# Audio tower block: norm roots as powers on GpSimd, projections in plain fp32 on two row tiles

## The chip, the cores and the metric

The kernel runs on one core of one Trainium2 chip. The metric is device time in microseconds (us) of one execution; lower is better. The profile comes from one execution that the hardware profiler recorded. Engine names in the rows: PE is TensorE (PEld its weight loads), DVE is VectorE, ACT is ScalarE, POOL is GpSimd, SP is SyncE, which issues DMAs.

## What is computed

The input x is 64 x 64 x 256 (batch, feature, time). All arithmetic is fp32, D is 64 throughout.

```python
# 1. softmax pooling: windows of 8 time steps -> h[64, 32, 64]
scores  = einsum('bwkf,of->bwko', xp, w) + b
pooled  = sum(xp * softmax(scores, axis=2), axis=2)
# 2. attention on layernorm(h): 16 query heads, one key/value head
q, k, v = heads(ln(h) @ wq.T), split(ln(h) @ wkv.T)
q, k    = rmsnorm(rope(q), q_norm_w), rmsnorm(rope(k), k_norm_w)
h       = h + (softmax(mask(q @ k.T / 8)) @ v) @ wo.T
# 3. mixture of 8 experts, top 2, on tokens t = layernorm(h)
rw, re  = top_k(softmax(t @ router.T), 2);  rw /= rw.sum()
out     = h + t + sum_e combine[e] * (gelu(t @ w1[e] + b1[e]) @ w2[e] + b2[e])
```

There are four kinds of norms, and each needs 1/sqrt(mean square + eps): the layernorm ahead of attention (called ln1), the one ahead of the experts (ln2), the rms norm of the keys, and that of the queries.

## The kernel before

The 2048 tokens (64 batches x 32 windows) go through in four quarters q of 512 tokens, and each quarter in four tiles of 128. Five engines run their own programs, each in an order that is written out by hand; `pe_order()` (line 97) lists TensorE's jobs and the PSUM region of each, and the lists of calls at the ends of the other blocks (lines 407, 640, 1088) are the orders of POOL, ACT and DVE. Engines wait on semaphores; an engine runs its list strictly in order, so whatever stands behind a waiting instruction waits too.

TensorE's jobs, by the names used below: `score` (scores of the pooling, one per half of x), `wb` (pooling weights spread to rows, eight of them), `hT` (transpose of h), `xT` (transpose of the normed tokens), `A` (query projection, four calls per quarter, line 1295), `kv` (key/value projection, line 1285), `D` (rotation of the queries by position, four calls of eight matmuls per quarter, line 1332), `KT` (keys transposed), `ss`, `ssT` (square sums of the queries, and their transpose), `S` and `PV` (attention, one per tile), `OP` (output projection), `yT`, `x2T` (transposes around ln2), `lg` (router logits, line 1403), `cT`, `cb` (gates spread to rows), `L1`, `L2` (experts, line 1419), `zT` (transpose of the result). `FILLERS` (line 55) puts matmuls on zeros ahead of some jobs.

The inverse roots are computed on DVE by `rsqrt` (line 807): a first guess from the bits of the number, then two refining steps, eight small instructions, each of which waits for the one before (`link`). With the instruction that divides by 64 and adds eps ahead of it that makes nine. `ln1` (line 922), `ln2` (line 1016), `keys` (line 937) and `query_scales` (line 966) call it; `keys(1)` and `keys(2)` carry ln1 of the next quarter through the same chain, so there are ten chains on 4 or 8 columns and four (the queries) on 64 columns.

The projections that follow a norm (`A`, `kv`, `lg`, `L1`) run in the format fp32r, and split each operand in a high and a low part to keep the accuracy. ACT copies the transposed tokens from PSUM to all 128 rows of `xs` (`xs_hi`, `xs2_hi`), DVE then replaces rows 64 to 127 by what the rounding lost (`xs_lo` line 931, `xs2_lo` line 1026). The weights stand in two parts as well (`wqT`, `wkvT`, `routerT`, `w1s`): ACT copies the high part (`wq_hi`, `small_hi`), POOL computes the low part (`lo_part` line 363, `expert_weights`). An `A` call is then four matmuls of 128 rows x 512 columns.

After the transposed scores of a tile (`by_query`) DVE takes the row maximum (`row_max`), POOL subtracts it (`less_max`) and multiplies by the inverse norms of the queries (`scale`, line 325, which waits for `query_scales`), ACT takes the exponential, DVE sums and inverts (`sums`), POOL multiplies (`normalise`), DVE transposes back (`by_key`), and TensorE runs `PV`.

Of the kernel before, what the change touches and what calls it, by code (L numbers as in the profile page):

```python
# [96 lines left out]
def pe_order():  # L97

    p0, p1, p2, b4, b5 = "P0", "P1", "P2", "B4", "B5"
    return [  # L100
        (("score", 0), b4), (("wb", 0, 0), p1), (("wb", 0, 1), p2), (("hT", 0), b4), (("wb", 0, 2), p2),
        (("score", 1), b5), (("wb", 0, 3), p0), (("xT", 0), b4), (("A", 0, 0), p1), (("A", 0, 1), p2), (("hT", 1), b4),
        (("A", 0, 2), p0), (("kv", 0), b5), (("A", 0, 3), p1), (("wb", 1, 0), p2), (("D", 0, 0), p1), (("D", 0, 1), p0),
        (("D", 0, 2), p2), (("ss", 0), b5), (("xT", 1), b4), (("wb", 1, 1), p1), (("wb", 1, 2), p0), (("KT", 0), b5),
        (("ssT", 0), b4), (("A", 1, 0), p2), (("D", 0, 3), p1), (("kv", 1), b5), (("wb", 1, 3), p2), (("S", 0), p0),
        (("A", 1, 1), p1), (("S", 1), p2), (("hT", 2), b4), (("S", 2), p1), (("A", 1, 2), p0), (("A", 1, 3), p2),
        (("S", 3), p1), (("D", 1, 0), p0), (("D", 1, 1), p2), (("D", 1, 2), p0), (("KT", 1), b5), (("D", 1, 3), p1),
        (("ss", 1), b4), (("S", 4), p2), (("PV", 0), p0), (("ssT", 1), b5), (("PV", 1), p2), (("S", 5), p1),
        (("PV", 2), p0), (("PV", 3), p2), (("xT", 2), b4), (("hT", 3), b5), (("OP", 0), p2), (("A", 2, 0), p1),
        (("yT", 0), b4), (("A", 2, 1), p2), (("kv", 2), b4), (("A", 2, 2), p1), (("S", 6), p0), (("A", 2, 3), p2),  # L110
        (("x2T", 0), b4), (("S", 7), p1), (("D", 2, 0), p2), (("lg", 0), b4), (("D", 2, 1), p1), (("D", 2, 2), p2),
        (("PV", 4), p1), (("D", 2, 3), p0), (("KT", 2), b4), (("L1", 0, 0), p2), (("L1", 0, 1), p0), (("S", 8), p1),
        (("ss", 2), b4), (("PV", 5), p2), (("ssT", 2), b4), (("S", 9), p0), (("cT", 0), b5), (("PV", 6), p2),
        (("PV", 7), p1), (("xT", 3), b4), (("S", 10), p2), (("OP", 1), p1), (("A", 3, 0), p0), (("cb", 0, 0), p2),
        (("yT", 1), b5), (("cb", 0, 1), p1), (("A", 3, 1), p0), (("A", 3, 2), p2), (("kv", 3), b4), (("S", 11), p1),
        (("A", 3, 3), p0), (("L2", 0), b5), (("x2T", 1), b4), (("PV", 8), p0), (("D", 3, 0), p2), (("lg", 1), b5),
        (("D", 3, 1), p0), (("D", 3, 2), p1), (("PV", 9), p2), (("D", 3, 3), p0), (("KT", 3), b4), (("ss", 3), b5),
        (("S", 12), p1), (("S", 13), p2), (("PV", 10), p1), (("ssT", 3), b4), (("PV", 11), p0), (("zT", 0), b4),
        (("S", 14), p1), (("OP", 2), p2), (("S", 15), p0), (("yT", 2), b5), (("L1", 1, 0), p1), (("cT", 1), b4),
        (("L1", 1, 1), p0), (("cb", 1, 0), p2), (("cb", 1, 1), p1), (("x2T", 2), b4), (("PV", 12), p0), (("L2", 1), b5),  # L120
        (("PV", 13), p1), (("PV", 14), p2), (("PV", 15), p1), (("lg", 2), b5), (("OP", 3), p1), (("yT", 3), b4),
        (("cT", 2), b4), (("L1", 2, 0), p1), (("cb", 2, 0), p2), (("x2T", 3), b5), (("L1", 2, 1), p0), (("zT", 1), b4),
        (("lg", 3), b5), (("cb", 2, 1), p1), (("L2", 2), b4), (("L1", 3, 0), p2), (("zT", 2), b5), (("L1", 3, 1), p0),
        (("cT", 3), b4), (("cb", 3, 0), p1), (("cb", 3, 1), p2), (("L2", 3), b5), (("zT", 3), b4),
    ]
# [1366 lines left out]
```

## Time and profile before

| | us |
|---|---|
| median of 2 runs (208.82 to 209.6) | 209.21 |
| the profiled execution | 204.26 |
| its span, first to last instruction | 202.4 |
| PE busy / DVE busy / ACT busy / POOL busy | 175.1 / 159.1 / 119.0 / 82.1 |
| TensorE's mean granted clock | 0.983 of full |

Busy time counts instructions that an engine runs; a matmul's record reaches from its start to the end of its pipeline, so records overlap, and the pitch of back-to-back jobs is read from their starts. The profiled execution lies 1.86 us above its span, the median of the runs 4.95 us above the profiled execution.

### The profile page before, as it was taken

The page shows a single profiled execution, that of the slowest core. Times are in us where ns is not written, and L with a number is a line of the kernel's source. Part 1 is how long each engine was busy: PE and PEld are TensorE (multiplying, and loading weights), DVE is VectorE, ACT ScalarE, POOL GpSimd, SP SyncE. Part 2 cuts the span into 40 slices and gives each one's busy share as a digit, 9 for nine tenths or more (in the row PEclk, how much of TensorE's full clock was granted, in tenths as well). Part 3 has the DMA queues.
Part 4 walks back from the last instruction along what each step waited for, and adds up shares of the span by engine and source line. Part 5 has one row for each costly group of instructions (what it writes and reads, how often), then busy time and mean ns, then how long its engine had stood idle before and what let it go on. Part 6 is the DMA issues. An engine that isn't in the chain of part 4 may idle for free.

```text
span 202.4 us, 4535 instructions
## 1 busy us (share of the span) xinstructions
PE 175.1 (87%) x1746; PEld 118.7 (59%) x1746; DVE 159.1 (79%) x411; ACT 119.0 (59%) x174; POOL 82.1 (41%) x94
## 2 busy tenths in 40 slices
PE   7489996679898899998799999999999698976963
PEld 4145553479684793475687558668836443745631
DVE  2027776898899998878998998999897997677851
ACT  2000206636677886669859787978843766247460
POOL 1000418680069478783760469394049263000000
PEclk9999999969999999999999999999999969999999
DMA  4869997000000000000000000000000000000000
GB/s 129 258 202 240 368 348 132 0 2 3 0 3 0 5 0 3 0 5 0 5 0 0 3 3 0 0 0 5 5 0 20 10 0 0 3 0 0 31 26 26
DMA packets 7318, 9.28 MB, mean 46 GB/s; under 512 B 1921, under 2 KB 6657, under 8 KB 7169
## 3 DMA queue, kind: packets, MB, share of 16 engines
q1 hardware_dynamic: 6464, 7.81, 13.1%
q10 hardware_dynamic: 832, 1.19, 2.2%
q8 instruction: 14, 0.23, 0.5%
q14 instruction: 8, 0.06, 0.1%
HBM read 8.47 MB, written 0.52 MB: 44 GB/s over the span
## 4 chain that ended last, share of the span: by engine, by line
PE 37%; DVE 33%; issue 10%; ACT 7%; DMA 5%; POOL 4%; SPq 1%; DVEq 0%; ACTq 0%; POOLq 0%
PE ps_P L1340 7%; PE ps_P L1383 7%; PE ps_P L1371 5%; DMA x_sb<-x 5%; DVE x_sb L1080 4%; PE ps_B L1236 3%; PE ps_B L1249 2%; DVE row_stat L996 2%; ACT q_sb L490 2%; POOL sq_sb L330 2%; DVE probT L1005 2%; DVE sq_sb L985 2%; PE ps_P L1304 2%; PE ps_B L1392 2%; PE ps_P L1260 1%
## 5 line engine op out<-in xcount | busy, mean ns | idle before, releaser
L490 ACT ACTIVATE q_sb<-ps_P 128x1024 f32<-128x1024 f32 x32 | 32.4, 1026 | 10.2 <-PE ps_P L1371 6.8
L1340 PEld LDWEIGHTS ps_P<-q_sb,rot_sb 128*128 128x128 f32 x256 | 30.9, 200 | 4.9 <-issue 4.9
L1340 PE MATMUL ps_P<-q_sb,rot_sb 128*128 128x128 f32 x256 | 32.6, 287 | 1.0 <-ACT q_sb L490 1.0
L337 POOL TENSOR_TENSOR sq_sb<-sq_sb,row_stat 128x512 f32<-128x512 f32 x16 | 16.7, 1048 | 18.7 <-DVE row_stat L997 18.7
L490 ACT ACTIVATE qr_sb<-ps_P 128x1024 f32<-128x1024 f32 x16 | 16.4, 1023 | 10.5 <-PE ps_P L1340 10.5
L322 POOL TENSOR_TENSOR sq_sb<-sq_sb,row_stat 128x512 f32<-128x512 f32 x16 | 16.8, 1048 | 12.2 <-DVE row_stat L991 12.2
L330 POOL TENSOR_TENSOR sq_sb<-sq_sb,rq 128x512 f32<-128x512 f32 x16 | 17.6, 1104 | 6.7 <-DVE rq L817 6.2
L1304 PE MATMUL ps_P<-xs,wqT 128*128 128x512 f32 x64 | 18.0, 411 | 1.9 <-DVE xs L935 1.8
L1371 PE MATMUL ps_P<-probT,x_sb 64*128 64x512 f32 x64 | 18.5, 660 | 1.1 <-DVE sq_sb L985 0.6
L1383 PE MATMUL ps_P<-q_sb,woT 64*64 64x256 f32 x256 | 14.7, 379 | 0.4 <-ACT q_sb L490 0.2
L1304 PEld LDWEIGHTS ps_P<-xs,wqT 128*128 128x128 f32 x64 | 11.1, 188 | 6.5 <-issue 2.5
L577 ACT ACTIVATE sq_sb<-sq_sb 128x512 f32<-128x512 f32 x16 | 10.1, 629 | 7.9 <-POOL sq_sb L330 7.9
L1383 PEld LDWEIGHTS ps_P<-q_sb,woT 64*64 64x64 f32 x256 | 10.7, 133 | 3.9 <-ACT q_sb L490 1.6
L1236 PE MATMUL ps_B<-zeros 128*64 128x256 f32 x42 | 11.9, 435 | 1.2 <-POOL zeros L392 1.2
L1005 DVE STREAM_TRANSPOSE probT<-sq_sb 128x512 f32<-128x512 f32 x16 | 11.0, 690 | 1.9 <-POOL sq_sb L337 1.8
L1080 DVE TENSOR_TENSOR x_sb<-ps_P,x_sb 128x1024 f32<-128x1024 f32 x8 | 9.6, 1212 | 2.9 <-PE ps_P L1436 2.9
L996 DVE TENSOR_REDUCE row_stat<-sq_sb 128x16 f32<-128x512 f32 x16 | 10.6, 661 | 1.3 <-ACT sq_sb L577 1.2
L490 ACT ACTIVATE xs<-ps_B 128x512 fp32r<-128x512 f32 x8 | 6.6, 822 | 8.4 <-PE ps_B L1282 7.2
L985 DVE STREAM_TRANSPOSE sq_sb<-ps_P 128x512 f32<-128x512 f32 x16 | 11.0, 689 | 0.1
L1249 PE MATMUL ps_B<-x_sb,wz 128*32 128x256 f32 x64 | 7.9, 383 | 3.4 <-DMA x_sb<-x 3.4
L991 DVE TENSOR_REDUCE row_stat<-sq_sb 128x16 f32<-128x512 f32 x16 | 10.6, 663 | 0.2
L880 DVE TENSOR_TENSOR prod<-ps_P,x_sb 128x1024 f32<-128x1024 f32 x8 | 9.8, 1222 | 1.1 <-PE ps_P L1260 0.9
(154 smaller groups left out, 351.6 us busy)
## 6 DMA issues: line engine op xcount, KB each, us to landing
x_sb<-x SPq DMA_DIRECT2D x4, 512.0 KB, 8.0
x_sb<-x SPq DMA_DIRECT2D x2, 1024.0 KB, 10.9
rot_sb<-rot SPq DMA_DIRECT2D x1, 2048.0 KB, 12.3
cst<-const ACTq DMA_DIRECT2D x1, 565.0 KB, 4.1
qr_sb<-wq_t ACTq DMA_DIRECT2D x2, 256.0 KB, 6.3
woT<-wo_t SPq DMA_DIRECT2D x2, 256.0 KB, 11.8
out<-prod SPq DMA_DIRECT2D x4, 128.0 KB, 1.9
qr_sb<-w_t SPq DMA_DIRECT2D x2, 128.0 KB, 11.8
```

The lines of the kernel that those rows point to most:

```text
L322: nc.gpsimd.tensor_tensor(r, r, row_stat[:, n % PROB_RING, 0, :].unsqueeze(2).to_broadcast([P, H, W]), ALU.subtract).then_inc(S["less_max" ...
L330: nc.gpsimd.tensor_tensor(r, r, rq[:, n, :].unsqueeze(2).to_broadcast([P, H, W]), ALU.mult).then_inc(S["logits_ready"], 1)
L337: nc.gpsimd.tensor_tensor(r, r, row_stat[:, n % PROB_RING, 2, :].unsqueeze(2).to_broadcast([P, H, W]), ALU.mult).then_inc(S["prob_ready"], 1)
L490: return nc.scalar.activation(o, i, ACT.Copy)
L985: nc.vector.transpose(prob[:, n % PROB_RING, :, :].rearrange("p (g a) s -> p g (a s)", g=2), t[:, :].rearrange("p (g n) -> p g n", g=2)[:, ...
L1005: nc.vector.transpose(probT[:, n % 2, :], flat_rows(n)).then_inc(S["prob_moved"], 1)
L1080: tt(h, t[:, :].rearrange("p (a n) -> p a n", a=2), h, ALU.mult).then_inc(is_freed("cb", s, i), 1)
L1236: mm(o[0:64, 0:256], zeros[:, 0:64], zeros[:, :], start=True, stop=True)
L1304: ins = mm(o[:, 512 * a:512 * a + 512], wqT[:, part, P * p:P * p + P], xs[:, q % 2, :], start=part == 0, stop=part == 1)
L1340: i = mm(o[:, P * t:P * t + P], rot_sb[:, 8 * k + t, :], q_sb[:, q % 2, 8 * k + t, :, :].rearrange("p a b -> p (a b)"), start=True, stop=True)
L1371: i = mm(o[:, 512 * s:512 * s + 512], values_sb[r, q % 2, T, :], probT[r, n % 2, :], start=True, stop=True)
L1383: i = mm(o[64 * h2:64 * h2 + 64, 512 * bb:512 * bb + 256], woT[r, h, :], o_sb[r, q % 2, h, :], start=a == 0, stop=a == NPAIR - 1)
```

## The change

Four things are done. The inverse root of a norm is two POOL instructions (`inverse_root`): scale by 1/64 and add eps, then raise to the power -0.5 from a tile of exponents. DVE's part of each norm is cut in two, one function ahead of the power and one behind it (`ln1_begin`, `ln1_end`, and so on), with a semaphore each way. The projections run in plain fp32: `A` and `L1` as pairs of matmuls on 64 rows each, rows 0 to 63 and rows 64 to 127, `kv` and `lg` on rows 0 to 63; the low parts, the copies of weights and the steps that made them go, and weights are loaded straight to where they are used. The orders of all engines are written anew, with other PSUM regions. `FILLERS` stays as it is.

```diff
-        wqT = sb("wqT", [P, 2, H * D], F32R)
-        wkvT = sb("wkvT", [P, 2, P], F32R)
+        wqT = sb("wqT", [P, H * D])
+        wkvT = sb("wkvT", [D, P])
...
+            def inverse_root(o, sums, eps, n):
+                link(nc.gpsimd.tensor_scalar(sums, sums, 1.0 / D, eps, ALU.mult, ALU.add))
+                return nc.gpsimd.tensor_tensor(o, sums, exponent[:, 0:n], ALU.pow)
+            def ln1_root(q):
+                pool.wait_ge(S["exponents"], 1)
+                pool.wait_ge(S["ln1_spread"], q + 1)
+                inverse_root(inverse[:, q, :], spread[:, q, :], EPS_LN, NT).then_inc(S["ln1_inverse"], 1)
+            def query_root(q):
+                wait_freed(pool, "ssT", q)
+                y, v = (b[:, NT * q:NT * q + NT, :].rearrange("p n h -> p (n h)") for b in (rq, rq_means))
+                inverse_root(y, v, EPS_RMS, NT * H).then_inc(S["scales"], 1)
...
-            def lo_part(parts, raw_w):
-                nc.gpsimd.tensor_tensor(parts[:, 1, :], raw_w, parts[:, 0, :].bitcast(F32), ALU.subtract)\
-            def expert_weights():
...
             def xs_by_batch(q):
-                wait_freed(act, "xT", q)
+                t = wait_filled(act, "xT", q)
+                act.wait_ge(S["xs_in"], q + 1)
                 if q:
                     wait_filled(act, "kv", q - 1)
-                copy(xs_b[:, :].rearrange("p (b t) -> p b t", t=W), batch_major(xs[:, q % 2, :]).bitcast(F32))\
+                copy(xs_b[:, :], t[0:D, :]).then_inc(is_freed("xT", q), 1)
...
-            def wq_hi():
-            def small_hi():
...
-            def rsqrt(y, v, t):
-                link(ts(y.bitcast(I32), v.bitcast(I32), -0.5, float(RSQRT_MAGIC), ALU.mult, ALU.add))
-                link(tt(t, y, y, ALU.mult))
-                link(tt(t, t, v, ALU.mult))
-                link(stt(out=t, in0=t, scalar=-10.0 / 3.0, in1=t, op0=ALU.add, op1=ALU.mult))
-                link(stt(out=y, in0=t, scalar=5.0, in1=y, op0=ALU.add, op1=ALU.mult))
-                link(tt(t, y, y, ALU.mult))
-                link(stt(out=t, in0=t, scalar=-0.5 * c ** 3, in1=v, op0=ALU.mult, op1=ALU.mult))
-                return stt(out=y, in0=t, scalar=1.5 * c, in1=y, op0=ALU.add, op1=ALU.mult)
...
+            def ln1_begin(q):
+                wait_freed(dve, "hT", q)
+                link(centred(h_sb[:, NT * q:NT * q + NT, :], 0))
+                square_sums(0, spread[:, q, :]).then_inc(S["ln1_spread"], 1)
+            def ln1_end(q):
+                dve.wait_ge(S["ln1_inverse"], q + 1)
...
+                normalised(ln_sb[:, q % 2, :, :, :], 0, inverse[:, q, :]).then_inc(S["ln_ready"], 1)
+            def keys_begin(q):
+                dve.wait_ge(S["keys_rotated"], q + 1)
+                red(spread[:, 2 * Q + q, :], key_tmp[:, :, :], AX, ALU.add).then_inc(S["key_spread"], 1)
+            def keys_end(q):
+                dve.wait_ge(S["key_inverse"], q + 1)
...
+            def query_means(q):
                 t = wait_filled(dve, "ssT", q)
+                nc.vector.tensor_copy(rq_means[:, NT * q:NT * q + NT, :], t[:, 0:P].rearrange("p (n h) -> p n h", n=NT)[:, :, 0:H])\
                     .then_inc(is_freed("ssT", q), 1)
-                rsqrt(y, v, tmp).then_inc(S["scales"], 1)
...
-            def xs_lo(q):
-                t = wait_filled(dve, "xT", q)
-                dve.wait_ge(S["xs_hi"], q + 1)
-                o = batch_major(xs[64:128, q % 2, :])
-                tt(o, t[64:128, :].rearrange("p (b t) -> p b t", t=W), o.bitcast(F32), ALU.subtract).then_inc(is_freed("xT", q), 1)
-            def xs2_lo(s):
...
             def kv(q):
...
-                    for part in range(2):
-                        i = mm(o[:, P * T:P * T + P], x_, wkvT[:, part, :], start=part == 0, stop=part == 1)
+                    i = mm(o[:, P * T:P * T + P], xs_b[:, P * T:P * T + P], wkvT[:, :], start=True, stop=True)
             def A(q, i):
...
-                    p = 2 * i + a
-                    for part in range(2):
-                        ins = mm(o[:, 512 * a:512 * a + 512], wqT[:, part, P * p:P * p + P], xs[:, q % 2, :],
-                                 start=part == 0, stop=part == 1)
+                    p, r = 2 * i + a, slice(64 * a, 64 * a + 64)
+                    ins = mm(o[:, 512 * a:512 * a + 512], wqT[r, P * p:P * p + P], xs[r, q % 2, :], start=True, stop=True)
...
-        (("A", 0, 2), p0), (("kv", 0), b5), (("A", 0, 3), p1), (("wb", 1, 0), p2), (("D", 0, 0), p1), (("D", 0, 1), p0),
+        (("A", 0, 2), p1), (("A", 0, 3), p2), (("kv", 0), b5), (("D", 0, 0), p0), (("wb", 1, 0), p1), (("xT", 1), b4),
```

`ln2` and `L1`, `lg` change in the same manner as `ln1` and `A`, `kv`. The new order shows at three places.

On DVE, the first ln1 and what follows it. Before: `ktmp` holds the centred tokens, `stat` the sums and the root, `ln_sb` the normed tokens, `prod` the product of x and its pooling weights.

```order
L900 TENSOR_REDUCE stat<-ktmp 128x4
L905 TENSOR_SCALAR stat<-stat 128x4
L809 TENSOR_SCALAR stat<-stat 128x4
L810 TENSOR_TENSOR stat<-stat 128x4
L811 TENSOR_TENSOR stat<-stat 128x4
L812 SCALAR_TENSOR_TENSOR stat<-stat 128x4
L813 SCALAR_TENSOR_TENSOR stat<-stat 128x4
L815 TENSOR_TENSOR stat<-stat 128x4
L816 SCALAR_TENSOR_TENSOR stat<-stat 128x4
L817 SCALAR_TENSOR_TENSOR stat<-stat 128x4
L913 TENSOR_TENSOR ln_sb<-ktmp,stat 128x512
L832 SCALAR_TENSOR_TENSOR key_gain<-norm_w 128x64
```

The same place of DVE's program now, with `sqd` the squares and `spread` and `inverse` what goes to POOL and comes back:

```order
L884 TENSOR_REDUCE stat<-h_sb 128x4
L885 SCALAR_TENSOR_TENSOR ktmp<-stat,h_sb 128x256
L889 TENSOR_TENSOR sqd<-ktmp 128x256
L890 TENSOR_REDUCE spread<-sqd 128x4
L896 TENSOR_TENSOR ln_sb<-ktmp,inverse 128x512
L824 SCALAR_TENSOR_TENSOR key_gain<-norm_w 128x64
L872 TENSOR_TENSOR prod<-ps_P,x_sb 128x1024 x2
L879 TENSOR_REDUCE pooledT<-prod 128x128
```

The nine instructions between the sum of squares and the normed tokens are gone, and nothing stands in their place; the `xs_lo` that stood between the two products of line 880 is gone too.

On TensorE, from the third projection call of the first quarter on. Before:

```order
L1304 MATMUL ps_P<-xs,wqT 128x512 x4
L1292 MATMUL ps_B<-wkvT,xs_b 128x128 x8
L1304 MATMUL ps_P<-xs,wqT 128x512 x4
L1260 MATMUL ps_P<-pool_ws,row_sel 128x256 x4
L1340 MATMUL ps_P<-q_sb,rot_sb 128x128 x24
```

And now:

```order
L1267 MATMUL ps_P<-xs,wqT 128x512 x4
L1256 MATMUL ps_B<-wkvT,xs_b 128x128 x4
L1302 MATMUL ps_P<-q_sb,rot_sb 128x128 x8
L1226 MATMUL ps_P<-pool_ws,row_sel 128x256 x4
L1248 MATMUL ps_B<-cst,ln_sb 128x128 x4
L1302 MATMUL ps_P<-q_sb,rot_sb 128x128 x8
L1267 MATMUL ps_P<-xs,wqT 128x512 x2
```

The first `D` call stands ahead of the `wb` call of x's second half now, and `xT` and an `A` call of the second quarter stand between the `D` calls of the first. An `A` call is two matmuls in place of four.

On POOL, the first tiles of attention (`row_stat` holds the row maxima, `rq` the inverse norms of the queries). Before:

```order
L322 TENSOR_TENSOR sq_sb<-sq_sb,row_stat 128x512 x2
L330 TENSOR_TENSOR sq_sb<-sq_sb,rq 128x512 x2
L322 TENSOR_TENSOR sq_sb<-sq_sb,row_stat 128x512
L330 TENSOR_TENSOR sq_sb<-sq_sb,rq 128x512
L337 TENSOR_TENSOR sq_sb<-sq_sb,row_stat 128x512
```

And now, with the queries' power behind the first subtraction and ln1 of the third quarter behind the third:

```order
L323 TENSOR_TENSOR sq_sb<-sq_sb,row_stat 128x512
L350 TENSOR_SCALAR rq_means<-rq_means 128x64
L351 TENSOR_TENSOR rq<-rq_means,exponent 128x64
L323 TENSOR_TENSOR sq_sb<-sq_sb,row_stat 128x512
L331 TENSOR_TENSOR sq_sb<-sq_sb,rq 128x512 x2
L323 TENSOR_TENSOR sq_sb<-sq_sb,row_stat 128x512
L350 TENSOR_SCALAR spread<-spread 128x4
L351 TENSOR_TENSOR inverse<-spread,exponent 128x4
L331 TENSOR_TENSOR sq_sb<-sq_sb,rq 128x512
```

Two powers have moved in between the steps that each tile of attention makes on POOL.

## Rows read from the trace of the kernel before

**Rows 1.** The page: busy time of each engine; shares of the chain that ended last

```profile
PE 175.1 (87%) x1746; PEld 118.7 (59%) x1746; DVE 159.1 (79%) x411; ACT 119.0 (59%) x174; POOL 82.1 (41%) x94
...
PE 37%; DVE 33%; issue 10%; ACT 7%; DMA 5%; POOL 4%; SPq 1%; DVEq 0%; ACTq 0%; POOLq 0%
```

**Rows 2.** Four stretches: width, busy us (and instructions) of PE, PEld, DVE, ACT, POOL, clock

```profile
0.00:42.40 42.40, 32.81 (x176) 18.89 (x176) 24.03 (x43) 12.14 (x19) 12.71 (x21) 1.00 0.69 200
42.40:101.00 58.60, 53.49 (x646) 40.78 (x646) 52.71 (x123) 42.35 (x62) 33.75 (x39) 0.97 0.01 2
101.00:161.00 60.00, 57.41 (x711) 40.40 (x710) 53.74 (x161) 43.60 (x63) 30.45 (x30) 1.00 0.01 4
161.00:202.40 41.40, 31.44 (x216) 18.61 (x216) 28.66 (x87) 20.95 (x31) 5.16 (x5) 0.96 0.03 10
```

**Rows 3.** DVE in order of time, the refining chain of ln1(0): start us, us, instruction

```profile
25.71 0.17 DVE L905 TENSOR_SCALAR stat<-stat 128x4 f32<-128x4 f32 x1
...
27.30 0.16 DVE L817 SCALAR_TENSOR_TENSOR stat<-stat 128x4 f32<-128x4 f32 x1
27.49 0.69 DVE L913 TENSOR_TENSOR ln_sb<-ktmp,stat 128x512 f32<-128x512 f32 x1
```

**Rows 4.** DVE in order of time, the refining chain of the first quarter's queries

```profile
58.28 0.19 DVE L809 TENSOR_SCALAR rq<-x_sb 128x64 int32<-128x64 int32 x1
...
60.06 0.44 DVE L817 SCALAR_TENSOR_TENSOR rq<-x_sb,rq 128x64 f32<-128x64 f32 x1
60.43 1.21 DVE L880 TENSOR_TENSOR prod<-ps_P,x_sb 128x1024 f32<-128x1024 f32 x1
```

**Rows 5.** Groups by line: busy us, mean ns; idle of DVE before, and its releaser

```profile
L935 DVE TENSOR_TENSOR xs<-ps_B,xs 64x512 fp32r<-64x512 f32 x4 | 4.2, 1055 | 3.1 <-ACT xs L490 3.0
...
L1030 DVE TENSOR_TENSOR xs<-ps_B,xs 64x512 fp32r<-64x512 f32 x4 | 2.8, 694 | 1.1 <-ACT xs L490 1.0
```

**Rows 6.** Groups by line, POOL's low parts of the small weights

```profile
L364 POOL TENSOR_TENSOR wkvT<-qr_sb,wkvT 128x128 fp32r<-128x128 f32 x1 | 0.5, 457 | 0.0
...
L364 POOL TENSOR_TENSOR routerT<-qr_sb,routerT 128x8 fp32r<-128x8 f32 x1 | 0.2, 208 | 0.0
```

**Rows 7.** PE in order of time: a PV call between D calls; two A calls and kv

```profile
104.83 1.13 PE L1371 MATMUL ps_P<-probT,x_sb 64*128 64x512 f32 x4
105.89 2.05 PE L1340 MATMUL ps_P<-q_sb,rot_sb 128*128 128x128 f32 x16
...
125.71 2.03 PE L1304 MATMUL ps_P<-xs,wqT 128*128 128x512 f32 x8
127.58 1.00 PE L1292 MATMUL ps_B<-wkvT,xs_b 128*128 128x128 f32 x8
```

**Rows 8.** PE in order of time, from the second score to the D calls; brackets: idle, releaser

```profile
23.83 3.65 PE L1249 MATMUL ps_B<-x_sb,wz 128*32 128x256 f32 x32
...
30.09 0.66 PE L1282 MATMUL ps_B<-cst,ln_sb 128*128 128x128 f32 x4
...
33.14 2.10 PE L1304 MATMUL ps_P<-xs,wqT 128*128 128x512 f32 x8 [1.82 <-DVE xs L935]
...
41.41 0.71 PE L1260 MATMUL ps_P<-pool_ws,row_sel 128*128 128x256 f32 x4 [2.47 <-DVE pool_ws L868]
42.44 7.16 PE L1340 MATMUL ps_P<-q_sb,rot_sb 128*128 128x128 f32 x48 [0.33 <-ACT q_sb L490]
...
66.85 5.60 PE L1340 MATMUL ps_P<-q_sb,rot_sb 128*128 128x128 f32 x48 [0.65 <-ACT q_sb L490]
```

**Rows 9.** PE and DVE in order of time, the last quarter

```profile
163.63 1.89 PE L1371 MATMUL ps_P<-probT,x_sb 64*128 64x512 f32 x4
...
181.03 0.17 DVE L905 TENSOR_SCALAR stat<-stat 128x4 f32<-128x4 f32 x1
...
182.81 0.69 DVE L913 TENSOR_TENSOR ln_sb<-ktmp,stat 128x512 f32<-128x512 f32 x1
...
184.98 0.69 DVE L1030 TENSOR_TENSOR xs<-ps_B,xs 64x512 fp32r<-64x512 f32 x1 [1.02 <-ACT xs L490]
```

More of the change, by code:

```diff
@@ L106, in pe_order @@
[L106 to L110, printed above, removed]
@@ L121, in pe_order @@
[L121 to L124, printed above, removed]
+        (("score", 0), b5), (("wb", 0, 0), p1), (("wb", 0, 1), p0), (("wb", 0, 2), p2), (("hT", 0), b4),
@@ L458, in _ @@
             normalise(11)
+            query_root(3)
             less_max(12)
@@ L1128, in _ @@
             by_query(5)
-            query_scales(1)
+            query_means(1)
             row_max(5)
-            xs_lo(2)
+            by_query(6)
             sums(4)
+            row_max(6)
+            sums(5)
+            expert_selectors()
             y_add(0)
-            ln2(0)
+            ln2_begin(0)
+            keys_begin(2)
+            ln2_end(0)
+            keys_end(2)
+            ln1_begin(3)
             by_key(4)
-            sums(5)
-            by_query(6)
             by_query(7)
-            row_max(6)
@@ L1140, in _ @@
-            xs2_lo(0)
+            row_max(7)
             by_key(5)
-            row_max(7)
             router(0)
-            keys(2)
             first_choice(0)
             second_choice(0)
+            ln1_end(3)
             sums(6)
+            by_query(8)
             sums(7)
-            by_query(8)
+            by_query(9)
             by_key(6)
+            query_means(2)
             row_max(8)
             by_key(7)
-            query_scales(2)
-            by_query(9)
             row_max(9)
-            xs_lo(3)
@@ L1199, in _ @@
             by_key(15)
-            xs2_lo(2)
+            ln2_end(2)
+            finish(0)
             router(2)
+            gate_hidden(1, 0)
             first_choice(2)
@@ L1204, in _ @@
             y_add(3)
-            ln2(3)
-            xs2_lo(3)
+            gate_hidden(1, 1)
+            ln2_begin(3)
+            ln2_end(3)
             gate_hidden(2, 0)
+            finish(1)
             router(3)
-            finish(1)
             gate_hidden(2, 1)
@@ L1406, in lg @@
                 for T in range(NT):
-                    for part in range(2):
-                        i = mm(o[:, E * T:E * T + E], xs[:, (s + 1) % 2, P * T:P * T + P], routerT[:, part, :],
-                               start=part == 0, stop=part == 1)
+                    i = mm(o[:, E * T:E * T + E], xs[0:D, (s + 1) % 2, P * T:P * T + P], routerT[:, :], start=True, stop=True)
                 done(i, "lg", s)
```

470 lines of the change are left out of this document (218 added, 252 removed).

## The prediction

> **What bounds the kernel now.** I read the page first: PE is busy 87% and DVE 79% of the span, and the chain that ended last lies 37% on PE and 33% on DVE [rows 1]. Two engines share the bound, so next I cut the span into stretches [rows 2]. In the head (to 42.4) PE is busy 32.8 of 42.4 us: it waits for x and then for DVE. In the two middle stretches PE is busy 53.5 of 58.6 and 57.4 of 60.0, DVE 52.7 and 53.7, while ACT stands at 42 to 44 and POOL at 30 to 34. The reader is to see that the middle is limited by PE and DVE at once, and that between 101 and 161 PE has only 2.6 us to give. In the end (from 161) no engine is full, PE 31.4 of 41.4: there the chain of the last quarter decides.
>
> Then I read DVE in order of time. A refining chain of ln1 begins at 25.71 and the next work begins at 27.49: 1.78 us for nine instructions of 0.17 us or less, each waiting for the one before [rows 3]. The queries' chain lasts from 58.28 to 60.43, 2.15 us [rows 4]. Last, the PE timeline of the head [rows 8] shows two waits for DVE: 1.82 ahead of the first A call, released by `xs_lo`, and 2.47 ahead of the first `wb` call of x's second half, released by DVE's softmax.
>
> **The change part by part: DVE.** Ten short chains at 1.78 make 17.8 us, four long ones at 2.15 make 8.6 [rows 3, 4]. `xs_lo` and `xs2_lo` make 4.2 + 2.8 = 7.0, and DVE idled 3.1 + 1.1 ahead of them [rows 5]. The four copies of `query_means` come in; by the first steps of the chains on 64 columns they cost 0.2 each [rows 4], 0.8 in all. DVE sheds 17.8 + 8.6 + 7.0 - 0.8 = 32.6 of its 159.1 us. In the middle it sheds seven short chains, four long ones, three `xs_lo`, two `xs2_lo`: 12.5 + 8.6 + 3.2 + 1.4 - 0.8 = 24.9 of 106.5, so its share there falls from 90% to 69%. DVE stops being a bound, and what is late next is PE.
>
> **POOL.** It sheds the low parts, all in the head. It gains sixteen pairs of a scaling and a power. The trace shows no power. From below, a pair on 4 columns costs two small POOL instructions, 2 x 0.21, and on 64 columns 2 x 0.32 by the slope from 8 to 128 columns [rows 6]. From above, a power as eight POOL steps, as many as the chain has, makes 8 x 0.21 = 1.7 and 8 x 0.32 = 2.6, plus the scaling. I take 0.9 for 4 columns, hand-overs in it, and 1.6 for 64: nearer to the low row, since it is one instruction. Sixteen pairs add 12 x 0.9 + 4 x 1.6 = 17.2 us to POOL, which is idle 118.6 - 64.2 = 54.4 us of the middle [rows 2]. That idle time hides them; if it did not, the queries' power would hold what stands behind it on POOL, the subtraction of the second tile, the first two `scale` steps and, through them, ACT's exponentials and PV. DVE waits 0.9 behind `ln1_end` and the like where nothing is placed between begin and end, as at the first and last norm. There the handover still takes half of what the chain did.
>
> **TensorE.** An A or L1 call goes from four fp32r matmuls on 128 rows to two fp32 ones on 64 rows each. Two A calls start at 125.71 and the next job at 127.58, a pitch of 0.935. A PV call has just the new form, two 64-row fp32 matmuls of 512 columns (four records), and takes 105.89 - 104.83 = 1.06 between D calls [rows 7]. That the two tiles run side by side follows from D: 48 records of 128 columns in 5.60 [rows 8] are 0.117 each, so 512 columns would be 0.47 and four in a row 1.87, not 1.06. So 24 calls cost between nothing and 24 x 0.125 = 3.0 more. I take 0.8, because the calls often come in twos and the difference belongs to the change of form at their edges. `kv` and `lg` replace eight matmuls by four that count as eight records, at D's 0.117 per record 0.93, against kv's 1.00 [rows 7]: nothing.
>
> The trace shows a call between jobs of another form at 1.06 against a pitch of 0.935 [rows 7]. The Trainium skill, TensorEngine Tiling, Key Properties, says that a change of the tiling mode drains TensorE; the 0.125 agrees with a short drain, and a full one is the third rival below.
>
> **Head.** What stands ahead of `xT(0)` on PE stays, with the second score in it (23.83, 3.65 long), so `xT(0)` starts at about 30 as before [rows 8]. `xs_lo` (1.06) and its handover leave the path to A(0,0): 1.2 of the 1.82. The handover to POOL for ln1(0) is hidden behind PE's score and fillers. The 2.47 goes, since D(0,0) stands ahead of `wb(1,0)` now and fills it. The first 48 D records took 7.16 against 5.60 for 48 later ones [rows 8]; the granted clock is 0.97 in that stretch [rows 2] and the slow records follow the wait. I take half of the 1.56 back. Head: 1.2 + 2.5 + 0.8 = 4.5.
>
> **Middle.** PE's idle time is 5.1 + 2.6 = 7.7 [rows 2]. The lower end is no gain (the waits are PE's own, for PSUM regions that ACT frees), the upper end all of it. DVE falls to 69%, so most waits for it go, but in-order engines leave some: I take 60%, 4.6.
>
> **End.** On the last chain ln2(3) runs from 181.03 to 182.81; 0.9 for POOL's pair instead saves 0.9. `xs2_lo(3)` (0.69 and a handover) saves 0.8 [rows 9]. ln2(2) and `xs2_lo(2)` stand in DVE's queue ahead of the last tiles' steps and delay PV, whose call at 163.63 took 1.89 against 1.13 at full clock [rows 7, 9]. I take 1.6 for both together. End: 3.3.
>
> **Sum.** 4.5 + 4.6 + 3.3 - 0.8 = 11.6 against the profiled execution's 204.26: 192.7. The median of the runs stands 2.4% above that execution (209.21 / 204.26), so I scale: 209.21 - 11.9 = 197.3.
>
> **The rivals.** *All of PE's waiting goes.* Head 1.8 + 2.5 + 1.6, middle 7.7, half of the 10.0 idle in the end: 18.6, and 190.2 on the runs' scale. For it: DVE loses a fifth of its work. Against: the tail's chain is only shortened in two places.
>
> *PE keeps its waits.* If the middle's idle time is due to PSUM regions and ACT, only 1.2 in the head and 1.7 in the end come, less 0.8: 207.1. For it: PE is at 96% between 101 and 161, and a busy PE may hide the same stalls in other places. Against: two of the head's waits carry DVE's name.
>
> *A full drain at every change of form.* A call then costs its record's length, 1.13, in place of the pitch of 0.935 [rows 7]: 24 x 0.2 = 4.7 in place of 0.8, so 7.7 saved, 201.3.
>
> *The power is slow: slower than before.* The place is `query_root` on POOL, behind the first subtraction and ahead of the second and of `scale` in each quarter. The chain it replaces took 2.15, so up to there it costs nothing. Beyond that each us holds the first tiles of four quarters: 4 us per us. It decides from 4 x (p - 2.15) > 11.6 + 4.2, p = 6.1 us for 64 columns; at p = 10 the sum is 31.4 - 11.6 = 19.8 worse, 229.5. For it: no row shows a power, and a routine of many steps per element is possible. Against: it would need twenty times the 0.32 of a plain instruction.
>
> *The row tiles do not run side by side.* The change then doesn't do what it says: each call grows by 0.9, 24 x 0.9 = 21.6 in place of 0.8, 9.2 worse, 218.6. PV's pitch speaks against it.
>
> **How the numbers follow.** Forecast 0.60, all waiting goes 0.14, full drain 0.06, PE keeps its waits 0.12, slow power 0.06, no side by side 0.02. Faster by over 2%, which is about what a measurement of this kernel can tell from no change (under 205.0), gets the first three: 0.80. Within 2%: 0.12. Slower: 0.08. The range is 189 to 206: it takes in the second case at 190.2 and the drain, and leaves out the power's tail and most of the case at 207.
>
> **What would show it.** Right: the first A call starts near 32 and the first D call before 40; DVE is busy 125 to 130 us in all; POOL's power takes under 1 us on 4 columns and under 2.5 on 64; A calls keep a pitch of 0.94 to 1.06; PE's idle time in the middle falls to about 3 us. Wrong: POOL's `scale` waiting behind a power, DVE idle between begin and end for more than 1.5 us again and again, A calls at 1.8, or PE as busy as before over a middle of the same length.

## The result and the profile after

| | before | after |
|---|---|---|
| median of the runs, us | 207.61 (10 runs, 203.22 to 209.6) | 238.49 (11 runs, 237.94 to 239.68) |
| ratio after to before, 95% interval | | 1.1714 (1.1669 to 1.176) |
| the profiled execution, its span, us | 204.26, 202.4 | 239.53, 237.7 |

The kernel is 17% slower; 197.3 us had been forecast, in a range of 189 to 206. (The ratio is formed from undisturbed runs alone; the medians over all runs stand at 1.149.)

The page of the kernel after, first the busy times, then the chain that ended last by engine:

```profile
PE 187.4 (79%) x1746; PEld 113.9 (48%) x1746; DVE 130.2 (55%) x279; ACT 114.2 (48%) x171; POOL 134.7 (57%) x122
...
POOL 38%; PE 27%; DVE 19%; issue 8%; ACT 3%; DMA 3%; POOLq 1%; SPq 0%; DVEq 0%; ACTq 0%
```

Against [rows 1], DVE lost 28.9 us of work, close to what was forecast, and POOL won 52.6 where 17.2 less the low parts had been expected. POOL's share of the chain went from 4% to 38%. PE has 237.7 - 187.4 = 50.3 us without work where it had 27.3, and, though it has the same 1746 matmul records, 12.3 us more of work; together, 23.0 + 12.3, that is the growth of the span, 35.3.

The groups by line name the cause. The columns are: busy us, mean ns of one, then the engine's idle time ahead of them and its releasers. Line 350 scales and adds eps, line 351 is the power, line 331 is `scale`:

```profile
L351 POOL TENSOR_TENSOR rq<-rq_means,exponent 128x64 f32<-128x64 f32 x4 | 42.2, 10552 | 0.3
L331 POOL TENSOR_TENSOR sq_sb<-sq_sb,rq 128x512 f32<-128x512 f32 x16 | 16.6, 1046 | 0.5
L351 POOL TENSOR_TENSOR inverse<-spread,exponent 128x4 f32<-128x4 f32 x12 | 12.4, 1030 | 1.0
L350 POOL TENSOR_SCALAR spread<-spread 128x4 f32<-128x4 f32 x12 | 2.8, 235 | 57.2 <-DVE spread L890 52.9 <-DVE spread L917 4.0
```

A power on 64 columns takes 10.55 us, one on 4 columns 1.03. A plain product over 512 columns (line 331) takes 1.05: 64 columns of powers cost ten times 512 columns of products. The four powers lie within 10.55 to 10.56 us, though what the other engines do beside them differs, so nothing speaks for an outside cause of their length. All four stand whole on the chain that ended last (start us, us, engine, line):

```profile
66.03 10.55 POOL rq L351
95.12 10.57 POOL rq L351
135.65 10.56 POOL rq L351
174.13 10.55 POOL rq L351
```

Where POOL's ten microseconds go is seen in order of time (start us, us; in brackets the idle time before and its releaser), here in the first quarter of attention:

```profile
65.70 0.25 POOL L350 TENSOR_SCALAR rq_means<-rq_means 128x64 f32<-128x64 f32 x1 [2.50 <-DVE rq_means L932]
...
65.94 0.44 PE L1240 MATMUL ps_B<-cst,pooledT 128*128 128x128 f32 x2
66.03 10.55 POOL L351 TENSOR_TENSOR rq<-rq_means,exponent 128x64 f32<-128x64 f32 x1
...
66.22 5.52 PE L1302 MATMUL ps_P<-q_sb,rot_sb 128*128 128x128 f32 x48
...
68.20 0.42 DVE L890 TENSOR_REDUCE spread<-sqd 128x4 f32<-128x256 f32 x1
76.54 1.05 POOL L323 TENSOR_TENSOR sq_sb<-sq_sb,row_stat 128x512 f32<-128x512 f32 x1
77.55 2.05 POOL L331 TENSOR_TENSOR sq_sb<-sq_sb,rq 128x512 f32<-128x512 f32 x2
78.63 0.63 ACT L594 ACTIVATE sq_sb<-sq_sb 128x512 f32<-128x512 f32 x1 [11.31 <-POOL sq_sb L331]
```

ACT stands from 67.3 on, since its next instruction is the exponential of a tile that `scale` has not delivered; its copies of the D results are queued behind that. DVE has nothing from 68.6 on. PE runs its D calls till 71.7 and then waits for those copies. All three hang on one instruction of POOL. The waits of the whole execution (us in total, times, longest) say the same:

```profile
ACT sq_sb L594 <- POOL sq_sb L331: 48.5, 10, 11.9
DVE row_stat L953 <- ACT sq_sb L594: 35.3, 7, 12.3
```

In the kernel before, the same two waits (there on lines 577 and 996) were 7.9 and 1.2 us. Last, TensorE's clock. The first stretch lies ahead of the first power; then a stretch that holds a power and one behind it take turns (columns as in [rows 2]):

```profile
42.40:60.00 17.60, 14.62 (x167) 10.53 (x166) 10.88 (x12) 11.74 (x20) 13.52 (x18) 1.00 0.01 2
60.00:80.00 20.00, 11.08 (x131) 7.54 (x131) 7.91 (x14) 5.28 (x10) 15.26 (x7) 0.78 0.01 2
80.00:92.00 12.00, 11.37 (x147) 7.87 (x149) 9.08 (x16) 9.09 (x14) 11.01 (x12) 0.79 0.01 2
92.00:108.00 16.00, 7.07 (x104) 3.96 (x102) 2.08 (x5) 3.67 (x7) 15.61 (x9) 0.81 0.00 1
108.00:130.00 22.00, 20.86 (x210) 15.24 (x218) 17.24 (x47) 15.91 (x25) 13.61 (x17) 0.83 0.00 1
130.00:148.00 18.00, 14.50 (x197) 6.49 (x181) 7.98 (x15) 9.75 (x13) 16.33 (x7) 1.00 0.01 2
148.00:172.00 24.00, 21.17 (x198) 15.28 (x198) 15.95 (x44) 18.70 (x30) 15.37 (x20) 0.86 0.01 2
172.00:190.00 18.00, 8.23 (x115) 3.42 (x111) 7.36 (x13) 4.20 (x6) 16.91 (x9) 0.74 0.00 1
```

PE works 7 to 14.5 us of each power's stretch, and from the first power on the granted clock is 0.74 to 0.86 in six of the seven stretches: part of the work runs at the lower of its two levels, 1.2 GHz in place of 2.4. A job of 16 D records shows both, one from the head and one after the first power:

```profile
38.90 2.02 PE L1302 MATMUL ps_P<-q_sb,rot_sb 128*128 128x128 f32 x16 [0.49 <-ACT q_sb L510]
...
80.31 3.75 PE L1302 MATMUL ps_P<-q_sb,rot_sb 128*128 128x128 f32 x16 [8.57 <-ACT qr_sb L510]
```

2.02 us, and 3.75 behind a wait of 8.57, at a granted clock of 0.50 from 80.3 to 84.1. With the same 1746 records on both sides, that is where PE's additional busy time comes from.

### The profile page after: what moved, and what is told of

It is laid out like the page before. It is cut to its first block, busy times and chain, and to the rows that moved or that the text cites. A ratio compares the mean times of both kernels' runs of the same rounds, so it can differ in the third digit from the quotient of the medians.

```text
span 237.7 us, 4426 instructions
## 1 busy us (share of the span) xinstructions
PE 187.4 (79%) x1746; PEld 113.9 (48%) x1746; DVE 130.2 (55%) x279; ACT 114.2 (48%) x171; POOL 134.7 (57%) x122
## 4 chain that ended last, share of the span: by engine, by line
POOL 38%; PE 27%; DVE 19%; issue 8%; ACT 3%; DMA 3%; POOLq 1%; SPq 0%; DVEq 0%; ACTq 0%
POOL rq L351 18%; PE ps_P L1345 4%; POOL inverse L351 4%; PE ps_B L1215 3%; DMA x_sb<-x 3%; POOL sq_sb L331 3%; PE ps_P L1302 3%; POOL sq_sb L338 3%; PE ps_B L1202 2%; POOL sq_sb L323 2%; DVE x_sb L1039 2%; PE ps_B L1354 2%; POOL sq_sb L345 2%; DVE ln_sb L896 2%; PE ps_P L1333 1%
## 5 line engine op out<-in xcount | busy, mean ns | idle before, releaser
L351 POOL TENSOR_TENSOR rq<-rq_means,exponent 128x64 f32<-128x64 f32 x4 | 42.2, 10552 | 0.3
L350 POOL TENSOR_SCALAR spread<-spread 128x4 f32<-128x4 f32 x12 | 2.8, 235 | 57.2 <-DVE spread L890 52.9
L953 DVE TENSOR_REDUCE row_stat<-sq_sb 128x16 f32<-128x512 f32 x16 | 10.8, 676 | 35.3 <-ACT sq_sb L594 35.3
L1345 PE MATMUL ps_P<-q_sb,woT 64*64 64x256 f32 x256 | 17.5, 431 | 9.8 <-ACT q_sb L510 9.8
L1267 PE MATMUL ps_P<-xs,wqT 64*128 64x512 f32 x64 | 21.4, 775 | 1.1 <-ACT xs L510 0.7
L1354 PE MATMUL ps_B<-cst,x_sb 128*128 128x64 f32 x32 | 6.1, 354 | 15.7 <-ACT x_sb L510 15.7
L331 POOL TENSOR_TENSOR sq_sb<-sq_sb,rq 128x512 f32<-128x512 f32 x16 | 16.6, 1046 | 0.5
L1354 PEld LDWEIGHTS ps_B<-cst,x_sb 128*128 128x128 f32 x32 | 5.5, 259 | 18.9 <-ACT x_sb L510 17.4
L1202 PE MATMUL ps_B<-zeros 128*64 128x256 f32 x42 | 12.7, 458 | 1.2 <-POOL zeros L411 1.2
L351 POOL TENSOR_TENSOR inverse<-spread,exponent 128x4 f32<-128x4 f32 x12 | 12.4, 1030 | 1.0
```

The lines of the kernel that those rows point to most:

```text
L331: nc.gpsimd.tensor_tensor(r, r, rq[:, n, :].unsqueeze(2).to_broadcast([P, H, W]), ALU.mult).then_inc(S["logits_ready"], 1)
L351: return nc.gpsimd.tensor_tensor(o, sums, exponent[:, 0:n], ALU.pow)
L1202: mm(o[0:64, 0:256], zeros[:, 0:64], zeros[:, :], start=True, stop=True)
L1267: ins = mm(o[:, 512 * a:512 * a + 512], wqT[r, P * p:P * p + P], xs[r, q % 2, :], start=True, stop=True)
L1345: i = mm(o[64 * h2:64 * h2 + 64, 512 * bb:512 * bb + 256], woT[r, h, :], o_sb[r, q % 2, h, :], start=a == 0, stop=a == NPAIR - 1)
L1354: i = mm(o[:, D * n:D * n + D], y_sb[:, P * n:P * n + P], cst[:, C_SUM2:C_SELC], start=True, stop=True)
```

## The experiments

Each ratio is against runs of the kernel before on the same chip. Medians of the kernel before differ by up to 2% from round to round, so a difference of medians is firm only within a round: runs 1 to 4 are of one round, 5 to 8 of a second, 9 and 10 of one each, and after was measured apart. "After" is the changed kernel, "burst" the stretch of a quarter in which its first tiles wait for POOL.

**1. The queries' power undone.** After, with the refining chain of the queries on DVE again; all else stays, the other twelve powers too.

```diff
-                nc.vector.tensor_copy(rq_means[:, NT * q:NT * q + NT, :], t[...])
+                ts(v, tv, 1.0 / D, EPS_RMS, ALU.mult, ALU.add).then_inc(is_freed("ssT", q), 1)
+                wait_freed(dve, "ssT", q)
+                rsqrt(y, v, tmp).then_inc(S["scales"], 1)
...
-            query_root(0)
             less_max(1)
             scale(0)
```

> The changed kernel with one part undone: the inverse roots of the queries are computed by the refining chain on DVE again, at the place of query_means; the eight small instructions that go back to DVE take 2.15 us a quarter. Theory A (the loss is the queries' power, 10.55 us in POOL's queue four times): the span falls from 237.7 by 4 x 10.5 = 42, less what the DVE chain adds where it waits, to 194 to 200, and POOL busy falls from 134.7 to about 92. Rival B (the small powers, the handovers and the new order cost too): the span stays above 208.

Measured: 204.07 us (203.19 to 206.12), ratio 0.9818 (0.9745 to 0.989). Putting the four powers back into chains takes off 238.49 - 204.07 = 34.4 us by the medians. The span, 201.5, lies between the two theories, nearer to A: the powers of the queries explain the slowdown, and what is left of the change is a small gain of 1.8%, not the 11.6 us of the sum. TensorE's clock is back at 0.982.

**2. and 3. A cheap instruction in the power's place.** In the first the queries' power, in the second all sixteen powers are replaced by a product of the sums with themselves. The norms are then not inverse roots; the instructions' places, waits and sizes are those of after.

```diff
-                return nc.gpsimd.tensor_tensor(o, sums, exponent[:, 0:n], ALU.pow)
+                return nc.gpsimd.tensor_tensor(o, sums, sums, ALU.mult)
```

> The changed kernel with the power of the queries' 64 columns replaced by a plain product of the same shape, so the scaling of the scores is not the reference's. Theory A: that instruction takes 0.3 in place of 10.55, and the span falls to what the forecast had for a cheap power, 190 to 198. Rival B: above 208.

> The changed kernel with all sixteen powers replaced by plain products of the same shapes, so no norm is the reference's. Theory A: the twelve small powers (1.03 each, of which a product leaves 0.2) lie beside other work, so the span is within 4 us of the run that replaces only the four large ones. Rival C (the round trip over POOL is on the path at every norm): 12 x 0.8, some 8 to 10 us below that run.

Measured: 196.39 us (ratio 0.9413, 0.9378 to 0.9448) and 191.7 us (0.9181, 0.9135 to 0.9226). With 64 columns at the price of a plain instruction the kernel takes about what was forecast, 197.3. The page of the first:

```profile
PE 173.8 (89%) x1746; PEld 106.3 (55%) x1746; DVE 130.7 (67%) x279; ACT 114.5 (59%) x171; POOL 94.1 (48%) x122
```

PE's busy time is back at 173.8 at a granted clock of 1.000, with as many records as after's 187.4. POOL has 40.6 us less than in after, and the span is 237.7 - 194.5 = 43.2 shorter: each us of the power costs about a us of the kernel. The twelve small powers cost 4.7 us by the medians and 4.3 by the spans (190.2 in the second run), a little above theory A's 4 and half of rival C's 8 to 10. One of them, ln1(0), in order of time, POOL and DVE alone, first in after and then with the product (run 3):

```profile
27.04 0.19 POOL L350 TENSOR_SCALAR spread<-spread 128x4 f32<-128x4 f32 x1 [25.76 <-DVE spread L890]
27.32 1.02 POOL L351 TENSOR_TENSOR inverse<-spread,exponent 128x4 f32<-128x4 f32 x1
28.37 0.69 DVE L896 TENSOR_TENSOR ln_sb<-ktmp,inverse 128x512 f32<-128x512 f32 x1 [1.53 <-POOL inverse L351]
```

```profile
26.85 0.19 POOL L350 TENSOR_SCALAR spread<-spread 128x4 f32<-128x4 f32 x1 [25.55 <-DVE spread L890]
27.13 0.20 POOL L351 TENSOR_TENSOR inverse<-spread 128x4 f32<-128x4 f32 x1
27.36 0.69 DVE L896 TENSOR_TENSOR ln_sb<-ktmp,inverse 128x512 f32<-128x512 f32 x1 [0.71 <-POOL inverse L351]
```

**4. The power in pieces.** After, with the 64 columns cut in four, each piece directly ahead of the `scale` of its own tile, so that the first tile waits for 16 columns only.

```diff
-            query_root(0)
             less_max(1)
+            query_root(0)
             scale(0)
+            query_root(1)
             scale(1)
```

> The changed kernel with each queries' power cut in four pieces of 16 columns, each directly ahead of the scale step of its tile; by the two shapes seen, 1.03 at 4 columns and 10.55 at 64, a piece takes 0.4 + 16 x 0.159 = 2.9 us. If the loss is latency ahead of the first tile, that tile waits 2.9 in place of 10.55 and the later pieces lie in POOL's idle time: span 210 to 218. If the loss is POOL's time in the bursts, which is the same 42 us, the span stays at 230 to 240.

Measured: one run, 245.66 us, its span 243.9: no better than after, and 4 us above the window for POOL's time too. POOL's groups show 16 pieces:

```profile
L351 POOL TENSOR_TENSOR rq<-rq_means,exponent 128x16 f32<-128x16 f32 x16 | 47.1, 2946 | 1.3
```

1.03, 2.95 and 10.55 us for 4, 16 and 64 columns lie on one line, 0.39 + 0.159 us per column: cutting saves nothing of the total and adds the constant part twelve times over, 47.1 - 42.2 = 4.9 us, about what the window was missed by. ACT still waits 47.2 us for `scale`. By this one run it is POOL's time within the burst that counts, not how late its first result is.

**5. The power alone in the kernel before.** Before, with the queries' chain replaced by the two POOL instructions, ahead of `scale(4q)`; no other part of the change.

```diff
-                rsqrt(y, v, tmp).then_inc(S["scales"], 1)
...
+                link(nc.gpsimd.tensor_scalar(v, v, 1.0 / D, EPS_RMS, ALU.mult, ALU.add))
+                nc.gpsimd.tensor_tensor(y, v, exponent[:, :], ALU.pow).then_inc(S["scales"], 1)
```

> The kernel before with one part of the change alone: the queries' inverse roots as a power on POOL, directly ahead of the first scale step of each quarter; DVE only copies the means. Theory A: a power of 10.55 us takes the place of a chain of about 2.4, so each quarter's attention starts 8 us later and nothing else in that order can fill it: 25 to 34 us above the kernel before. Rival D (the old order has enough other work for PE meanwhile, and the loss is the new order's): under 15 above.

Measured: 244.92 us, ratio 1.2 (1.1899 to 1.2102), by that ratio some 41 us more than before. Rival D is out: the new order and the fp32 projections are not needed for the loss. It is larger than theory A's 25 to 34, too. Its clock, 0.898, with PE busy 185.3 us against 175.1, fits a second cost beside the waits; no run separates the two.

**6. The plain fp32 projections alone.** Before, with `A`, `kv`, `L1` and `lg` in plain fp32 and without the low parts; refining chains and orders stay.

```diff
-                    for part in range(2):
-                        ins = mm(o[...], wqT[:, part, P * p:P * p + P], xs[:, q % 2, :], ...)
+                    ins = mm(o[...], wqT[r, P * p:P * p + P], xs[r, q % 2, :], start=True, stop=True)
```

> The kernel before with the projections in plain fp32 alone (pairs of 64-row matmuls for A and L1, no low parts, no splitting of weights), all roots on DVE and the old order with the dropped steps left out. If the row tiles run side by side at 1.06 or less a call, DVE's 7.0 us of splitting and the waits around it go: 4 to 9 us below the kernel before. If they don't, 24 calls grow by 0.9: 10 to 20 above.

Measured: 200.6 us, ratio 0.984 (0.9775 to 0.9906). By that ratio the gain is some 3.3 us, just short of the 4 to 9 expected, and far from the 10 to 20 of loss. This half of the change gains, alone, as large a share as run 1 with the new order and the small powers beside it.

**7. No power at all.** Run 1, with the ten norms on few columns on DVE's refining steps too (here twelve chains, since the new order doesn't join ln1 and the keys), in after's order.

```diff
-                dve.wait_ge(S["ln1_inverse"], q + 1)
+                dve.wait_ge(S["ln1_spread"], q + 1)
+                inverse_root(inverse[:, q, :], spread[:, q, :], EPS_LN)
```

> The changed kernel with all inverse roots back on DVE as refining chains, in the new order: what is left of the change is plain fp32 and the order. Theory A (twelve small powers give DVE 12 x 1.8 us and cost nothing): 4 to 8 us above the run that has only the queries' chain on DVE. Rival C (the round trip over POOL costs as much as the chain, and DVE has room at 70%): within 3 us of that run.

Measured: 215.62 us, ratio 1.0584 (1.0511 to 1.0657). The small powers are worth 215.62 - 204.07 = 11.5 us in this order by the medians of two rounds, 13.4 by the spans (214.9 and 201.5), more than either expectation. The new order with chains on DVE is slower than the old one: run 6, in the same round, has the same projections, chains on DVE (ten short ones in place of twelve) and the old order, and is 15.0 us quicker. DVE's work is 157.8 us again, and POOL now waits for the row maxima and sums that stand behind the chains (run 1 had 11.8 and 12.1 on these two lines):

```profile
POOL sq_sb L339 <- DVE row_stat L935: 25.7, 6, 7.8
POOL sq_sb L324 <- DVE row_stat L929: 23.1, 8, 8.8
```

**8. The queries' chain earlier.** Run 1, with `ssT` ahead of the third `S`, the chain ahead of the third row maximum, and `less_max(2)` ahead of `scale(0)`; in the third and fourth quarter the chain goes behind the first row maximum, so that POOL's first subtraction can start earlier.

```diff
+            query_means(0)
             by_query(2)
             row_max(2)
-            query_means(0)
```

> The changed kernel with the queries' chain on DVE, and that chain placed otherwise: for the first quarter the transpose that feeds it moves two tiles ahead on PE and the chain one tile ahead on DVE, POOL subtracts the third tile's maxima ahead of the first scale step; for the third and fourth quarter the row maximum of the first tile stands ahead of the chain. POOL waited 3.2 us for the first chain in the run without this; 1 to 3 us below that run. If the wait is only moved to another engine: the same.

Measured: 207.33 us, ratio 1.0144 (1.001 to 1.0278): a miss: the 1 to 3 us less did not come, and by its ratio it is slower than run 1. The stretches show that the time is lost far from the first quarter, in a stretch with a lowered clock (run 1 had 1.00 there and 11.88 us of DVE's work, not 9.46):

```profile
120.00:140.00 20.00, 18.95 (x159) 11.54 (x156) 9.46 (x19) 12.71 (x19) 10.76 (x16) 0.83 0.00 1
```

DVE waits there 8.8 us for TensorE's `yT`. Whether the moved chains or the clock came first stays open.

**9. The refining steps on POOL.** After, with the queries' power replaced by ten plain POOL instructions, the refining steps of before (DVE adds eps and makes the guess).

```diff
-                inverse_root(y, v, EPS_RMS, NT * H).then_inc(S["scales"], 1)
+                link(ptt(t, y, y, ALU.mult))
+                link(ptt(t, t, v, ALU.mult))
+                link(pts(u, t, 1.0, -10.0 / 3.0, ALU.mult, ALU.add))
...
+                ptt(y, t, y, ALU.mult).then_inc(S["scales"], 1)
```

> The kernel after, whose queries' power is replaced by the refining steps of before on 64 columns, as ten plain POOL instructions (DVE adds eps and makes the first guess); the result is the reference's again. A plain scaling of 64 columns took 0.25 us on POOL, so with hand-overs the ten take 2.5 to 3.3 us where the power and its scaling took 10.8. Theory A (each us of POOL ahead of the first tiles' scaling costs four, from the first on: the product of the two-instruction run gave 196.4 at about 0.6 us, the power 238.5 at 10.8, a slope of 4.1): 204 to 208. Rival B (up to some 2 us are hidden behind DVE's row maxima, as the price of a slow power was worked out before): 196 to 201, and then this is the quickest kernel that computes the reference. Rival C (the chain of ten hand-overs is slower than its instructions): POOL's ten take over 4 us and the time is above 210.

Measured: 210.18 us, ratio 1.0116 (1.0055 to 1.0176). The ten take 66.09 to 70.02, 3.93 us, more than the 3.3 allowed for:

```profile
66.09 0.29 POOL L376 TENSOR_TENSOR rq_tmp<-rq 128x64 f32<-128x64 f32 x1 [2.78 <-DVE rq L948]
...
69.74 0.32 POOL L385 TENSOR_TENSOR rq<-rq_tmp,rq 128x64 f32<-128x64 f32 x1
70.02 1.05 POOL L324 TENSOR_TENSOR sq_sb<-sq_sb,row_stat 128x512 f32<-128x512 f32 x1
```

So theory A's number falls, with rival C's reading of the hand-overs nearly met, but A's slope holds roughly. Three kernels that differ in what POOL does at this place (run 9 also in the guess on DVE ahead of it), each from the first of these instructions to what stands behind the last; each slope is against the row above:

| at `query_root` on POOL | us | median us | us per us |
|---|---|---|---|
| scaling and product (run 2) | 0.59 | 196.39 | |
| ten steps (run 9) | 3.93 | 210.18 | 4.13 |
| scaling and power (after) | 10.84 | 238.49 | 4.10 |

From DVE's copy of the means to the first `scale`, with the guess in it, the three take 1.90, 5.47 and 12.16 us in the first quarter, and the slopes become 3.9 and 4.2. Four quarters, about four us per us, and from the first on: no part of it shows as hidden, and rival B is out at 210. The slope is a net price: PE's busy time, 173.8, 180.7 and 187.4 us for the same 1746 records, is in it beside the waits.

**10. A shorter chain on DVE.** Run 1, without the last three steps of the queries' chain, the second refinement; the norms are then less accurate.

```diff
-                link(stt(out=y, in0=t, scalar=5.0, in1=y, op0=ALU.add, op1=ALU.mult))
-                link(tt(t, y, y, ALU.mult))
-                link(stt(out=t, in0=t, scalar=-0.5 * c ** 3, in1=v, op0=ALU.mult, op1=ALU.mult))
-                return stt(out=y, in0=t, scalar=1.5 * c, in1=y, op0=ALU.add, op1=ALU.mult)
+                return stt(out=y, in0=t, scalar=5.0, in1=y, op0=ALU.add, op1=ALU.mult)
```

> The kernel with the queries' chain back on DVE (204.1) without its last three steps, the second refinement: the norms of the queries are then right to about one part in ten thousand, and the factor 0.375 that the second refinement carried goes into the gain of the keys. The three steps take 3 x 0.26 = 0.78 us in each quarter's burst, on DVE. Theory A (what stands in the burst costs one to one, on DVE too, four times): 3.1 less, 200 to 202. Rival B (on DVE the chain lies beside POOL's subtractions, and the 7.7 us between it and the run with the plain product came from elsewhere): 203 to 205, no difference.

Measured: 199.96 us, ratio 0.9778 (0.9741 to 0.9814). The median lies a little under theory A's window, 4.1 below run 1, and the span 3.5 below. But the chip of this run was quicker with the kernel before too, 204.62 against 208.48, by nearly the same 4 us, and the ratios of the two (0.9818 and 0.9778) overlap. Whether DVE's chain in the burst costs one to one as well is not shown.

## Why the prediction was wrong

**The step that failed is the price of the power on 64 columns.** The part on POOL took 1.6 us for a scaling and a power, with 2.6 (and the scaling) as the upper bound, "nearer to the low row, since it is one instruction". It measured 10.84. The upper bound was no bound: it said what the power would cost if it were eight plain steps, and nothing in the trace said that it is. The lower row had the wrong shape, too. It made the cost nearly independent of the columns (0.21 for 8, 0.46 for 128), while the power goes by column, 0.159 us each, so the pair on 4 columns came out half as much again as forecast (27.04 to 28.37, 1.33 with its hand-overs, against 0.9), and that on 64 at seven times.

**"That idle time hides them" failed with it.** POOL had 54.4 idle us over the middle stretches before, but none at the place where the powers stand: POOL runs in order, and what follows the power there is what ACT, DVE and PE wait for. The table of run 9 gives the price of that place: a us there, once in each of the four quarters, costs the kernel about 4 us. The prediction had that slope in its fourth rival; the sum put the term at nothing.

**The rival named it.** "The power is slow" had the place, the queue behind it and the sign right. At 10.84 us its formula gives 4 x (10.84 - 2.15) - 11.6 = 23.2 more, 232.9 on the runs' scale; measured was 238.5. Its free 2.15 us do not show, as run 9's slope starts at 0.59. It got a chance of 0.06 because it "would need twenty times" a plain instruction; it needed 10.55 / 0.32 = 33 times.

**What held.** With the power cheap (run 2) the kernel takes 196.39, where 197.3 stood, so the sum's other terms, taken together, were near. That they meet within 1 us is partly luck: run 2 spends 0.59 us at the queries' place, the sum 1.6, and at four us per us 1.6 would have made it about 200.5. DVE is busy 130.2 us (125 to 130 was asked; 28.9 less than before, where 32.6 had been summed). The first A call starts at 32.68 and the first D call at 38.90, against "near 32" and "before 40". The row tiles run side by side: two A calls with `kv` behind them, in order of time.

```profile
35.54 1.99 PE L1267 MATMUL ps_P<-xs,wqT 64*128 64x512 f32 x8
37.36 1.05 PE L1256 MATMUL ps_B<-wkvT,xs_b 64*128 64x128 f32 x8
```

The pitch is (37.36 - 35.54) / 2 = 0.91, so the rival of the tiles one after the other (1.87) is out. The full drain asked 1.13 where 0.935 stood. A lone A call ahead of a D call shows what that is worth, first in the kernel before, where both have the form 128*128, and then in run 6, in the same order, where the form changes; both stretches are at a granted clock of 1.00:

```profile
54.62 1.17 PE L1304 MATMUL ps_P<-xs,wqT 128*128 128x512 f32 x4
55.75 2.02 PE L1340 MATMUL ps_P<-q_sb,rot_sb 128*128 128x128 f32 x16
```

```profile
51.78 1.13 PE L1239 MATMUL ps_P<-xs,wqT 64*128 64x512 f32 x4
52.84 2.05 PE L1274 MATMUL ps_P<-q_sb,rot_sb 128*128 128x128 f32 x16
```

The pitch is 1.06 with the change of form (1.06 again in after, from 43.56 to 44.62) and was 1.13 without one; ahead of other jobs a lone call of the old form took as little as 1.01 (183.97 to 184.98). So a call that stands alone is longer than one of a pair in either form, and at most 0.05 is left for the change of form: the full drain is out. The prediction compared a lone PV call with a pair of A calls, and its 0.125, which it put down to the change of form, is mostly the price of standing alone. The Trainium skill, TensorEngine Tiling, Key Properties, says that a change of the mode drains TensorE; here such a drain is worth no more than that 0.05.

**What was right for less reason than stated.** The sum spread its gain over head, middle and end and saw each small power as a saving on the path. Runs 3 and 7 show that the small powers still cost 4.7 us in the new order and that as chains they would cost some 11 to 13 more. And run 6 gains 1.6% without them and without a new order. The gain of 5.9% in run 2 needs a cheap inverse root for the queries, and none of the variants that compute it fully had one: DVE's chain gives 204.07, POOL's steps 210.18. A power outside the burst, ahead of the first row maxima, was not tried. The quickest kernels that compute the reference in full are those of runs 6 and 1, 1.6% and 1.8% under before, and the runs do not tell them apart.

## What to carry to other kernels

An operation that no trace shows has no upper bound: what "as many plain steps" would cost is a guess at its making, and a single instruction of it, run before the order is written around it, settles the price. Price it at the place where it stands: one us on an engine that is idle for half of the span cost about the full us here, four times over, because the engine's queue held what three others waited for. And when a small tile's cost looks cheap, ask whether it grows by column; here 4 columns paid off on POOL and 64 did not.

## What the runs showed of the hardware

- A power with two tensors on POOL goes by column: 0.39 + 0.159 us per column on 128 partitions (1.03 at 4, 2.95 at 16, 10.55 at 64), where a product of 64 columns took 0.29 (run 2) and one of 512 columns 1.05.
- The loss was more than the waits: behind stalls of some 8 us TensorE ran the same 16-record job in 3.75 us in place of 2.02, at a granted clock of 0.50, and PE's busy time grew by 13.6 us between run 2 and after with no record added.
- A chain of ten dependent instructions on POOL took 3.93 us, 0.39 each, for instructions of 0.24 to 0.45; the same kind of chain on DVE goes at some 0.25 a step on the same 64 columns (run 1, seven steps from 65.70 to 67.48).
- A lone projection call of two 64-row matmuls between jobs of 128 rows had a pitch of 1.06 us, lone ones of the old form, that of 128 rows too, 1.01 to 1.13: the change of form is worth 0.05 at most.
